# A GpSimd pause behind every gather of the first tile of a recommendation tower

## The diff under test

`PAUSE_AFTER` is 1 instead of 4. GpSimd writes `pause` behind each of the 32 gathers of tile 0 and no longer behind each fourth. Each write still waits for the write before it. The gathers of the other tiles have no pauses before or after.

```diff
-PAUSE_AFTER = 4
+PAUSE_AFTER = 1
```

## The program it belongs to

```python
e = jnp.stack([tbl_0[ids[:, 0]], ..., tbl_31[ids[:, 31]]], axis=1)   # 2048 x 32 x 64
p = e[:, ROW_IDX]                # the 496 pairs i < j of the 32 fields
q = e[:, COL_IDX]
z = jnp.einsum('bne,hne,bnh->bn', p, kernel, q)
h = jnp.concatenate([z, dense_ctx], axis=1)         # 496 + 16 = 512
h = jnp.maximum(h @ W_top1 + b_top1, 0.0)           # 512 x 512
h = jnp.maximum(h @ W_top2 + b_top2, 0.0)           # 512 x 256
y = h @ W_top3                                      # 256 x 1
```

## Where the time went without the edit

| | before |
|---|---|
| time, median of 3 | 795.82 us (795.77 to 795.88) |
| the profiled execution's own time | 795.95 us |
| its span | 794.1 us |
| PE (TensorE) busy | 754.4 us, 95% |
| DVE (VectorE) busy | 701.9 us, 88% |
| ACT (ScalarE) busy | 697.0 us, 88% |
| POOL (GpSimd) busy | 568.7 us, 72% |
| chain that ended last | PE 74%, ACT 8%, DVE 8%, issue 5%, POOL 4%, DMA 1% |
| gathers, line 364 | x512, 484.1 us busy, 946 ns each, 3.2 us to landing |

### Its profile

How to read it: one execution, slowest core, us unless ns; L and a number is a source line. 1 busy time by engine, 2 the same in 40 slices (tenths; PEclk the granted TensorE clock), 3 DMA queues, 4 the chain that set the end, 5 groups by cost and what they waited for, 6 DMA issues and landing times.

```text
span 794.1 us, 21477 instructions
## 1 busy us (share of the span) xinstructions
PE 754.4 (95%) x6940; PEld 477.7 (60%) x6940; DVE 701.9 (88%) x680; ACT 697.0 (88%) x5393; POOL 568.7 (72%) x597
## 2 busy tenths in 40 slices
PE   2888999999999999999999999999999999999998
PEld 1555566565666566666666566656566656666665
DVE  1698999999989999899899999899998998999874
ACT  0598899989999898998989899998989989899875
POOL 7777777777868777787777777777776877777010
DMA  3871111111111111111111111111111111101000
GB/s 90 265 219 28 28 28 29 24 26 24 26 23 25 23 25 27 21 24 27 24 25 22 27 23 25 24 26 24 24 25 24 23 25 26 25 22 22 2 1 1
DMA packets 33138, 28.29 MB, mean 36 GB/s; under 512 B 19705, under 2 KB 20738, under 8 KB 33026
## 3 DMA queue, kind: packets, MB, share of 16 engines
q0 software_dynamic: 16384, 16.81, 9.9%
q1 hardware_dynamic: 16642, 10.11, 4.5%
HBM read 26.87 MB, written 0.01 MB: 34 GB/s over the span
## 4 chain that ended last, share of the span: by engine, by line
PE 74%; ACT 8%; DVE 8%; issue 5%; POOL 4%; DMA 1%; DVEq 0%; POOLq 0%
PE T L631 31%; PE T L619 16%; PE psE L580 11%; PE psZ L647 10%; ACT prod L435 7%; PE psE L567 4%; POOL E L364 3%; DVE prod L505 3%; DVE prod_t L487 2%; DVE z L530 2%; DVE prod L508 1%; PE psZ L575 1%; POOL prod L374 1%; DMA E<-tbl,idx 1%; ACT eT L408 1%
## 5 line engine op out<-in xcount | busy, mean ns | idle before, releaser
L435 ACT ACTIVATE prod<-prod 128x64 f32<-128x64 f32 x2621 | 626.8, 244 | 8.9 <-DVE prod L505 7.2
L364 POOL DMA_INDIRECT E<-tbl,idx x512 | 484.1, 946 | 168.2 <-issue 109.8
L435 ACT ACTIVATION_READ_ACCUMULATOR prod<-prod 128x1 f32 x2621 | 499.3, 190 | 0.0
L631 PE MATMUL T<-kst,eT 64*128 64x512 f32 (+3 forms) x2304 | 345.5, 422 | 12.5 <-issue 5.1
L505 DVE TENSOR_TENSOR prod<-T,E 128x1024 f32<-128x1024 f32 x192 | 231.5, 1216 | 26.9 <-PE T L631 25.1
L487 DVE TENSOR_TENSOR prod_t<-T,eT 128x1024 f32<-128x1024 f32 x192 | 232.2, 1217 | 18.6 <-PE T L619 17.8
L619 PEld LDWEIGHTS T<-eT,kst 64*128 64x128 f32 x3072 | 193.5, 189 | 88.5 <-issue 38.2
L631 PEld LDWEIGHTS T<-kst,eT 64*128 64x128 f32 x2304 | 170.4, 190 | 91.8 <-issue 59.5
L619 PE MATMUL T<-eT,kst 64*128 64x128 f32 x3072 | 209.9, 278 | 2.3 <-issue 1.2
L530 DVE TENSOR_REDUCE z<-prod 128x16 f32<-128x1024 f32 (+5 forms) x161 | 139.0, 871 | 3.8 <-POOL prod L374 3.8
L374 POOL TENSOR_TENSOR prod<-prod 128x384 f32<-128x384 f32 (+2 forms) x71 | 79.5, 1120 | 40.2 <-DVE prod L505 26.2
(11 more groups left out here) (38 smaller groups left out, 88.1 us busy)
## 6 DMA issues: line engine op xcount, KB each, us to landing
E<-tbl,idx POOLq DMA_INDIRECT x512, 3.2
kst<-K_T SPq DMA_DIRECT2D x28, 256.0 KB, 3.8
w<-W_top SPq DMA_DIRECT2D x1, 1024.0 KB
kst<-K_T SPq DMA_DIRECT2D x4, 192.0 KB, 3.4
w<-W_top SPq DMA_DIRECT2D x1, 512.0 KB
z<-dense_ctx SPq DMA_DIRECT2D x16, 8.0 KB
idx<-ids SPq DMA_DIRECT2D x1, 240.0 KB, 4.5
y_out_dram<-y SPq DMA_DIRECT2D x7, 1.0 KB
```

The lines of the kernel that those rows point to most:

```text
L364: nc.gpsimd.indirect_dma_start(out=E[:, u, f, :], out_offset=None, in_=tables[f], in_offset=bass.IndirectOffsetOnAxis(ap=idx[:, t, f:f + 1 ...
L435: last = nc.scalar.activation(x, x, ACT.Copy, accum_out=z[:, t % 2, Z_COLUMNS[s][m]:Z_COLUMNS[s][m] + 1])
L631: last = nc.tensor.matmul(T[:, s_ring(t, s), bank + m * D:bank + (m + w) * D], eT[rows, t % 2, i // 2, :], kst[rows, at + m * D:at + (m + ...
```

## Forecast, written ahead of the run

GpSimd's gathers were taken to bound the first eighty microseconds: 795.8 + 9.6 - 0.5 = 804.9 us, or 807.5 us with a possible surcharge (3 in 10). It predicted 805.2 us, range 803.0 to 808.2 us.

## Timing with the edit

New time over old: 1.0123, so slower.

| | before | after |
|---|---|---|
| time, median of 6 | 795.81 us (795.77 to 796.29) | 805.56 us (805.51 to 806.38) |
| the profiled execution's own time | 795.95 us | 805.73 us |
| its span | 794.1 us | 803.9 us |
| PE busy | 754.4 us | 757.2 us |
| POOL busy | 568.7 us | 581.9 us |

The ratio is 1.0123, with a 95% interval of 1.011 to 1.0136: 9.75 us slower. GpSimd's busy time grew by 13.2 us, about 24 pauses of 0.54 us; the time grew by less, since a pause also takes the place of a part of the gap behind a gather.

What follows compares the result with a forecast made beforehand.

Steps and rivals of the forecast that it cites:

- The price of a pause: In tile 0's gathers on GpSimd: each of 24 added pauses adds 1.65 - 1.25 = 0.40 us, together 9.6 us.
- The start not added: At the identity matrix: TensorE starts 2.4 us later, not added to the 9.6 us, since the wait at 77.82 us swallows it.
- The first wait for GpSimd: At tile 1's third group: its gather moves from 75.27 to about 84.9 us, TensorE's transposes start at about 87.4 us.
- After that the gathers have slack again: Behind tile 1's third group: the gathers have slack again; no size given.
- 0.5 us given back by VectorE and ScalarE: While TensorE waits for the gathers, DVE and ScalarE catch up, which may take 0.5 us off the time.
- The surcharge of slow matmuls: After some 5 us idle before 87.4 us, TensorE's matmuls fall back to slow pace: about 2.5 us more, chance 3 in 10.

## Looking back

### Why the prediction came out right, and where a step of it did not

**The main cause.** The kernel is slower since GpSimd, which works without a gap over 0.35 us until tile 5, comes out of tile 0 9.72 us later (56.28 us instead of 46.56 us), and the other engines wait for it twice later on: TensorE for the gather that releases tile 1's third group of fields, and VectorE in tile 2 for products whose halves GpSimd adds together first. From the last of these waits on everything stands 9.78 us later. Shown by putting a like delay elsewhere: with 17 pauses between the gathers of tile 0 and tile 1, and tile 0 gathered as before, GpSimd was 9.93 us late and the kernel took 805.78 us, 9.87 us more. The price per pause holds the other way too: with no pause at all GpSimd was 3.31 us earlier and the kernel took 792.62 us against 795.91 us.

**The price of a pause: right.** It was put at 0.40 us, the 1.65 us between two gathers with a pause less 1.25 us without. 24 of them measured 9.72 us. The write itself takes 0.54 us, but the gap ahead of the next gather shrinks from 0.30 to 0.17 us. The page "DMA: Bandwidth & Descriptors" of the Trainium skill (section "SWDGE vs HWDGE vs iDMA") says that a core of GpSimd works out a gather's descriptors in software. The trace agrees so far: each gather keeps GpSimd busy for 0.94 us, and whatever is put between two gathers moves all later ones.

**The start not added: right.** TensorE starts at 16.42 us instead of 14.02 us. Putting only the identity matrix off, so that TensorE started at 16.30 us, gave 796.02 us, which is no change.

**The first wait for GpSimd: right.** The forecast had the whole delay pass to TensorE where it waits for tile 1's gathers. The transposes of tile 1's third group were forecast for about 87.4 us and came at 87.61 us; those of the second group for about 77 us and came at 77.54 us.

**"After that the gathers have slack again": wrong.** Tile 2's gathers have slack for TensorE, but GpSimd itself has no rest. It halves products from tile 2 on, and VectorE waited for that at four places in the kernel before, 3.8 us together. With a delay of 9.66 us put between the gathers of tile 1 and those of tile 2, where tile 2's gathers could swallow more than half of it, TensorE was only 4.0 us late at tile 2's third group, and the kernel still took 806.18 us, since VectorE then stood 5.52 us waiting for the first halving. With no pauses at all TensorE no longer waited at tile 1's third group, and the end still moved by the whole 3.3 us. So the others wait for GpSimd a second time, and the second place is the one that sets the end.

**0.5 us given back by VectorE and ScalarE: not seen.** The forecast took 0.5 us off since these two could catch up while TensorE waits. TensorE was 9.79 us late at the transposes and 11.37 us late one slot further on. In the end the delay was 9.8 us, GpSimd's own: with a wait for GpSimd behind, nothing that the others catch up can count.

**The surcharge of slow matmuls: it came, smaller, and was hidden.** The forecast held that TensorE might fall back to its slow pace after standing idle; it gave this 3 chances in 10 and 2.5 us, from 5 us of slow work, which it assumed and no row shows (and 804.9 + 2.5 is 807.4, not the 807.5 us it states). TensorE stood idle 3.63 and 3.20 us ahead of the two groups, the granted clock fell to 0.77, 0.84 and 0.88 in the stretches from 70 to 100 us (1.00 before), and eight matmuls took 2.96 us instead of 1.99 us. That made 11.37 - 9.79 = 1.6 us, gone by the first reduction of halved products in tile 2, where VectorE has to wait for GpSimd whether it comes 1.6 us later or not. The forecast had counted it in full to the end.

**How much of the number is luck.** The price and the first wait are not: they give 795.8 + 9.6 = 805.4 us. Luck is that the overlooked second wait passes on the same delay as the first. With GpSimd's halving left out of tile 2, so that only the first wait was left, the added pauses cost 9.53 us by the medians (796.24 and 805.77 us, with spreads of 3.0 and 2.5 us), about the same. Had the pauses stood behind the first wait, the same reasoning would have given some 4 us instead of 10.27 us. The 0.5 us taken off and the part of the surcharge added for its chance (805.2 instead of 804.9 us) were both wrong and nearly cancel.

### What to carry to other kernels

An engine that issues without a rest and feeds the others sets a pace of its own: price what you add to it by the distance between its starts, with and without, not by the added instruction's duration, and that price goes to the end if the others wait for it anywhere later. Look for the last such wait in the trace, not the first; a wait further on also hides losses that lie between the two. A pause that nothing needs is not free because its engine is only 72% busy; try the kernel without it.

### What the runs showed of the hardware that was not expected

TensorE runs the same instructions of the first tile at a different pace from one execution to the next. The kernel with GpSimd's halving put off to tile 3 has the program of the kernel before until tile 2, yet its transpose at 22.23 us already took 0.33 us, and in the profile of the kernel before those at 23.19 to 28.98 us took 0.47 us. It got ahead in tile 0, stood idle for 5.19 us instead of 1.92 us at the gather of 77.8 us, and ran slowly behind it. The page "TensorE: Matmul & The Clock Gate" of the Trainium skill (Part 1, "What's actually happening") says that the array runs at 1.2 or 2.4 GHz and that the number of slow matmuls at the start differs between runs of one kernel; the two traces agree, as far as two kernels with the same first tile can show it.

The granted clock doesn't always tell: between 15 and 36 us the profile of the kernel before gives 1.00, while 16 matmuls that later took 1.16 us (at 36.15 us) took 2.08 us (at 29.87 us). The same page (Part 1, "Seeing it yourself") warns that the recorded clock events have been seen to be unreliable; here the durations show what the clock doesn't.

How little idle time goes with it was not expected either. In the kernel with the pauses between the gathers of tile 1 and tile 2, TensorE stood idle for 2.60 us ahead of the transposes at 127.32 us, and its next eight matmuls took 3.21 us instead of 1.99 us, at a granted clock of 0.93 and 0.90 in the stretches from 120 to 140 us. In the changed kernel without halving in tile 2, 3.06 us of idle time were followed by 1.99 us.

VectorE's wait for GpSimd in tile 2 hides most of this. With it, the kernel before took 795.76 to 796.61 us in 13 executions and the changed kernel 805.51 to 806.38 us in eight, with mean clocks from 0.983 to 0.996. Without it, and with pauses behind every fourth gather, ten times lay between 794.40 and 797.36 us.
